# A macaron block on eight cores: the state matrices of its long convolution laid out with channels side by side, and the work around them reordered

## The chip, the cores and the metric

The kernel runs on the eight cores of one Trainium2 chip. Each core computes one of eight sequences by itself; no core waits for another, but all load from the chip's memory at the same time. The metric is the device time of the slowest core in microseconds, as the median of several executions. The five engines of a core are TensorE (PE, with its weight loads as PEld), VectorE (DVE), ScalarE (ACT), GpSimd (POOL) and SyncE (SP), which here issues nearly all transfers.

## The reference

Each core takes a sequence x of 1024 tokens with 128 channels and computes three residual blocks:

```python
x = x + 0.5 * ffn(layernorm(x), W1, b1, W2, b2)       # ternary weights, gelu
x = x + mixer(layernorm(x), ...)
x = x + 0.5 * ffn(layernorm(x), W1, b1, W2, b2)
```

The mixer is where the change lies. It projects to three streams, gives each a causal convolution of three taps, and multiplies two of them; the product runs through a long convolution whose filter is a sum of 16 decaying exponentials per channel:

```python
z = rmsnorm(u, pre_norm_w) @ in_proj_w.T
x2, x1, v = split(conv3(z) + short_b, 3)
h = sum(residues * exp(log_poles * t), states)        # 128 channels, 16 states
xv = x1 * v
y = (causal_conv(xv, h) + xv * D_skip) * x2
y = y @ out_proj_w.T + u
return y + gelu(zm @ l1.T) * (zm @ l2.T) @ l3.T       # zm = rmsnorm(y)
```

## The kernel before

Tokens are handled in four blocks of 256 (NB = 4), channels on 128 partitions. The program of each engine is written out by hand in its own function, in the order in which it runs; engines meet through semaphores only, so an instruction that waits holds all that stand behind it on its engine. Nothing is reordered by a planner.

The long convolution is cut into 32 chunks of 32 tokens (C = NC = 32). Channels are taken in four "quads" of 32, and for each channel index n within a quad the four quads are multiplied at once, by matrices that are zero outside four diagonal blocks. There are three passes of products:

- **State inputs** (L503): `v_mat` holds for each channel the 16 states' decay to the chunk's end times the residue. 64 products in f32 give each chunk's contribution to the states. DVE then runs them through a scan over the chunks (`scan`, L1050), two halves g = 0 and 1.
- **Inside a chunk** (L514): `t_mat` is the filter as a Toeplitz matrix; 96 products in f16, as a high and a low part.
- **From earlier chunks** (L528): `q_mat` holds the decay from the chunk's start, as interleaved high and low f16 parts in f32 cells; 96 products with the states' high part (`state_hi`, ACT, L751) and low part (`state_lo`, DVE, L1056). They add to the same PSUM tile as L514. Their end (`conv_mm`) lets DVE turn the result (`turn_y`, L1070) and gate it with x2 (`gate_y`).

The matrices are filled early. POOL and DVE zero them; ACT, DVE and POOL compute `v_all` (L905 on DVE) and `q_pairs`; SP places the diagonal blocks by DMA from SBUF to SBUF (L306 for v, L320 for q). In the layout before, the state or token index is innermost in a matrix: `v_mat[p, n, s]`, `q_mat[p, m, t]`. A product reads its weights as one contiguous row, but a block to be placed is a run of 16 or 32 elements per channel, 64 or 128 bytes.

Beside this run: `decay_c` (DVE L1025), the decay of one chunk spread over the scan; `ln_shift` (L1028); the three taps of x2, of which the last is done on ACT (`last_tap`, L723) and the other two on DVE (`add_taps`, L1042); `u_sb` (ACT L745); `l12_lo` on POOL (L1292), the low part of the gate's weights. `keep_warm` (L452) issues products of ones whose result nobody reads. Before L528, TensorE waits for `q_placed` and for both scans, issues four such products, and waits for `state_split` and `state_rest` of each half.

## Time and profile before

| | |
|---|---|
| timed runs, median (lowest to highest) | 84.67 us (84.67 to 85.01), 3 runs |
| the profiled execution | 84.24 us |
| its spans, first to last instruction | 79.2 to 82.5 us over the cores; core 5 the longest |
| busy on core 5 | PE 70.0 us (85%), DVE 66.5 (81%), ACT 51.2 (62%), POOL 40.4 (49%) |
| chain that ended last | PE 52%, DVE 22%, issue 10%, POOL 9%, ACT 4% |
| packets moved on core 5 | 12678, of which 10998 under 512 bytes |

The span runs from a core's first to its last instruction; what is measured as time lies a little above it. A busy share says little by itself, since several engines share the work of one stage; the chain of waits says which of them was late. A releaser in square brackets names what ended an engine's idle time, and "issue" there means that the profile shows no wait at all.

### The profile page before, as it was taken

What the parts mean: (1) busy time and instruction counts of PE and PEld (TensorE: products, weight loads), DVE (VectorE), ACT (ScalarE), POOL (GpSimd) and SP (SyncE); (2) the same over time, 40 slices, a digit from 0 to 9 for tenths busy, and PEclk for the clock granted to TensorE, in tenths of its full rate; (3) what the DMA queues carried; (4) which work ended last, traced back from release to release, by engine and by line L of the source; (5) the groups of instructions that cost most, each with busy time, mean ns of one, the idle gap of its engine ahead of it and who ended that gap; (6) DMA issues with size and microseconds to landing.
All of it is one profiled execution on the core that took longest, in us unless ns stands there. A gap on an engine that the chain in (4) does not pass through costs nothing.

```text
span 82.5 us, 2103 instructions; the slowest of 8 cores (79.2 to 82.5 us)
## 1 busy us (share of the span) xinstructions
PE 70.0 (85%) x760; PEld 58.4 (71%) x760; DVE 66.5 (81%) x213; ACT 51.2 (62%) x133; POOL 40.4 (49%) x62
## 2 busy tenths in 40 slices
PE   3872995599999999999699867959989999999960
PEld 2402663289997999799598735759979999679840
DVE  4953999999579998666999398789798988997770
ACT  3816591967287999964969512745360699858700
POOL 6661069857075558979700003690620305976800
PEclk9999999999999999999999999999999999999999
DMA  1379975500000000188121000000000000002203
GB/s 15 84 160 316 375 275 77 62 4 16 0 0 8 0 0 4 19 136 138 31 50 24 0 8 4 0 0 0 0 12 0 0 0 0 0 0 68 68 18 109
DMA packets 12678, 4.29 MB, mean 52 GB/s; under 512 B 10998, under 2 KB 11896, under 8 KB 12668
## 3 DMA queue, kind: packets, MB, share of 16 engines
q1 hardware_dynamic: 12660, 4.15, 20.8%
q8 instruction: 6, 0.10, 0.6%
q10 hardware_dynamic: 8, 0.01, 0.2%
q14 instruction: 4, 0.03, 0.2%
HBM read 3.07 MB, written 0.56 MB: 44 GB/s over the span
## 4 chain that ended last, share of the span: by engine, by line
PE 52%; DVE 22%; issue 10%; POOL 9%; ACT 4%; POOLq 0%; DVEq 0%; ACTq 0%
PE bank L383 10%; PE bank L576 4%; PE bank L334 3%; POOL rstd L1199 3%; PE banks L514 3%; PE bank L412 3%; PE bank L413 3%; PE bank L416 3%; PE banks L355 3%; POOL r_z L1199 3%; DVE bn L819 3%; PE bank L503 2%; PE banks L356 2%; DVE quad_of L966 2%; DVE h_lo L868 2%
## 5 line engine op out<-in xcount | busy, mean ns | idle before, releaser
L1199 POOL TENSOR_TENSOR rstd<-var,mhalf 128x2 f32<-128x2 f32 x12 | 9.2, 763 | 21.7 <-DVE var L833 15.8
L383 PE MATMUL bank<-w_wide,h 128*128 128x128 f32 x64 | 11.9, 315 | 0.0
L651 ACT ACTIVATE h<-banks,small_in 128x256 f32<-128x256 f32 x20 | 8.3, 481 | 3.0 <-PE banks L356 3.0
L383 PEld LDWEIGHTS bank<-w_wide,h 128*128 128x128 f32 x64 | 9.7, 218 | 0.1
L1199 POOL TENSOR_TENSOR r_z<-z_ss,mhalf 128x2 f32<-128x2 f32 x4 | 2.9, 714 | 13.3 <-DVE sq L1091 8.7
L779 ACT ACTIVATE g<-bank 112x256 f32<-112x256 f32 x12 | 4.6, 384 | 6.2 <-PE bank L564 5.5
L842 DVE TENSOR_SCALAR xn<-xres,mv,rstd 128x128 f32<-128x128 f32 x16 | 7.2, 491 | 1.2 <-POOL rstd L1199 0.8
L355 PE MATMUL banks<-xnT_hi,w 128*128 128x256 f16 x24 | 7.1, 325 | 1.1 <-DVE xnT_lo L858 1.0
L452 PE MATMUL bank<-ones_h 128*128 128x256 f16 x29 | 6.3, 362 | 1.3 <-DVE ones_h L959 1.3
L356 PE MATMUL banks<-xnT_lo,w 128*128 128x256 f16 x24 | 7.1, 323 | 0.0
L562 PE MATMUL bank<-zT_hi,l_hi 128*112 128x256 f16 x24 | 6.6, 274 | 0.0
L563 PE MATMUL bank<-zT_lo,l_hi 128*112 128x256 f16 x24 | 6.5, 272 | 0.0
L564 PE MATMUL bank<-zT_hi,l_lo 128*112 128x256 f16 x24 | 6.5, 272 | 0.0
L576 PE MATMUL bank<-mlpw,gg 112*128 112x128 f32 x48 | 6.1, 277 | 0.3 <-DVE gg L1114 0.3
L372 PE MATMUL bank<-w,h_hi 128*128 128x128 f16 x32 | 6.0, 227 | 0.5 <-DVE h_lo L868 0.4
L868 DVE TENSOR_TENSOR h_lo<-h,h_hi 128x256 f16<-128x256 f32 x9 | 5.8, 647 | 0.4 <-ACT h_hi L654 0.3
L576 PEld LDWEIGHTS bank<-mlpw,gg 112*128 112x128 f32 x48 | 5.7, 192 | 0.6 <-DVE gg L1114 0.6
L373 PE MATMUL bank<-w,h_lo 128*128 128x128 f16 x32 | 5.9, 225 | 0.0
L819 DVE BATCH_NORM_STATS2 bn<-xres 128x6 f32<-128x128 f32 x24 | 5.7, 278 | 0.2
L412 PE MATMUL bank<-xinT_hi,wk_hi 128*128 128x256 f16 (+1 forms) x24 | 5.4, 266 | 0.0
L413 PE MATMUL bank<-xinT_hi,wk_lo 128*128 128x256 f16 (+1 forms) x24 | 5.4, 265 | 0.0
L1114 DVE TENSOR_TENSOR gg<-bank,g 112x256 f32<-112x256 f32 x12 | 4.9, 418 | 0.6 <-ACT g L779 0.4
(171 smaller groups left out, 219.8 us busy)
## 6 DMA issues: line engine op xcount, KB each, us to landing
mlpw<-mlp_w SPq DMA_DIRECT2D x1, 592.0 KB, 7.8
mixw<-mix_w SPq DMA_DIRECT2D x1, 576.0 KB, 6.6
t_mat<-impulse_dram SPq DMA_DIRECT2D x4, 128.0 KB, 3.7
out<-xres SPq DMA_DIRECT2D x3, 128.0 KB, 2.1
xres<-x SPq DMA_DIRECT2D x2, 128.0 KB, 4.0
w_raw<-w1t SPq DMA_DIRECT2D x1, 256.0 KB, 5.3
w_raw<-w2t SPq DMA_DIRECT2D x1, 256.0 KB, 5.0
res_rows<-residue_rows SPq DMA_DIRECT2D x1, 256.0 KB, 5.2
```

The lines of the kernel that those rows point to most:

```text
L355: pe.matmul(o, w1[:, cut], xnT_hi[:, n % 2, :], start=True, stop=False)
L356: pe.matmul(o, w1[:, cut], xnT_lo[:, n % 2, :], start=False, stop=True).then_inc(up_done, 1)
L383: pe.matmul(o, h32[:, n % 2, f, cut], w2_wide[:, f - 1 if f else 0, :], start=False, stop=False)
L412: pe.matmul(o, wk_hi[:, k, wc], xinT_hi[:, at.start + k:at.stop + k], start=k == 0, stop=False)
L413: pe.matmul(o, wk_lo[:, k, wc], xinT_hi[:, at.start + k:at.stop + k], start=False, stop=False)
L562: pe.matmul(o, l12_hi[:, m, :], zT_hi[:, i % 2, :], start=True, stop=False)
L576: last = pe.matmul(o, gg[:, i, f, cut], l3[:, f, :], start=f == 0, stop=f == NG - 1)
L651: act.activation(h32[:, n % 2, f, :], ps, ACT.Gelu, bias=bias).then_inc(gelu_done, 1)
L819: last = dve.bn_stats(bn[:, which, t, :], xres[:, t, :])
L842: last = dve.tensor_scalar(dst[:, t, :], xres[:, tile, :], mv[:, which, tile, 0:1], rstd[:, which, tile:tile + 1], ALU.subtract, ALU.mult)
L868: dve.tensor_tensor(h_lo[:, n % 2, f, :], h32[:, n % 2, f, :], h_hi[:, n % 2, f, :], ALU.subtract)\
L1199: return pool.tensor_tensor(dst[:, at], src[:, at], mhalf[:, at], ALU.pow)
```

## The change

Three things are changed together.

The layouts: `q_all`, `q_pairs`, `q_mat` and `v_mat` get the channel index innermost (`q_mat[p, t, m]`, `v_mat[p, s, n]`), and DVE writes v into a new tile `v_cols` of that order. A block to be placed is then one run of 512 elements, 2 KB, per partition. The products' weights become columns with a step: `v_mat[:, :, n]`, `qm_parts[half, :, m, part]`.

The order: on ACT, `last_tap(0)` comes before the last block's `copy_v`. On DVE, the decay copy, one tap of the first half and `ln_shift` come before the last gates; the other tap of the first half comes ahead of `xvT_lo`; both scans and both `state_lo` come ahead of the taps of the second half. On POOL, `l12_lo` moves from between the splits of xvT to behind `state_rest`; TensorE waits for it at the first `gate_up` and not before the projections.

The products of ones: the four ahead of L528 are left out.

```diff
@@ -96,11 +96,11 @@
 
         lp_quads, res_rows = sb("lp_quads", [QUADS, C * S]), sb("res_rows", [P, C * S])
         quad_of = sb("quad_of", [QUADS, P])
-        v_all = sb("v_all", [P, C, S])
-        q_all, q_pairs = sb("q_all", [P, NM, C]), sb("q_pairs", [P, NM, C])
+        v_all, v_cols = sb("v_all", [P, C, S]), sb("v_cols", [P, S, C])
+        q_all, q_pairs = sb("q_all", [P, C, NM]), sb("q_pairs", [P, C, NM])
         h_cols, h_rows = sb("h_cols", [P, C]), sb("h_rows", [P, C])
         impulse = sb("impulse", [P, HW])
-        v_mat, q_mat, t_mat = sb("v_mat", [P, C, HALF]), sb("q_mat", [P, NM, P]), sb("t_mat", [P, C, P])
+        v_mat, q_mat, t_mat = sb("v_mat", [P, HALF, C]), sb("q_mat", [P, P, NM]), sb("t_mat", [P, C, P])
         decay, decay_c = sb("decay", [P, NM]), sb("decay_c", [P, NM, NC])
 
         def parts(t):
@@ -303,7 +303,7 @@
             sp.wait_ge(v_ready, 1)
             for q in range(QUADS):
                 rq = slice(q * C, (q + 1) * C)
-                sp.dma_start(v_mat[rq, :, q * S:(q + 1) * S], v_all[rq]).then_inc(v_placed, 16)
+                sp.dma_start(v_mat[rq, q * S:(q + 1) * S, :], v_cols[rq]).then_inc(v_placed, 16)
             sp.wait_ge(impulse_ready, 1)
             sp.dma_start(impulse_dram[:, :], impulse[:]).then_inc(impulse_stored, 16)
             sp.wait_ge(t_zeroed, ZERO_PIECES)
@@ -317,7 +317,7 @@
             for h in range(2):
                 for q in range(QUADS):
                     rq = slice(h * HALF + q * S, h * HALF + (q + 1) * S)
-                    sp.dma_start(q_mat[rq, :, q * C:(q + 1) * C], q_pairs[rq]).then_inc(q_placed, 16)
+                    sp.dma_start(q_mat[rq, q * C:(q + 1) * C, :], q_pairs[rq]).then_inc(q_placed, 16)
 
             for i in range(NB):
 
@@ -500,7 +500,7 @@
                 for n in interleaved(g):
                     h, m = divmod(n, NM)
                     k = m % (NM // 2) * NC
-                    last = pe.matmul(ps_state[g][h * HALF:(h + 1) * HALF, k:k + NC], v_mat[:, n, :],
+                    last = pe.matmul(ps_state[g][h * HALF:(h + 1) * HALF, k:k + NC], v_mat[:, :, n],
                                      xvT[:, n, :], start=True, stop=True, skip_group_check=True)
                 last.then_inc(state_mm, 1)
 
@@ -516,7 +516,6 @@
 
             pe.wait_ge(q_placed, 16 * 2 * QUADS)
             pe.wait_ge(scanned, 2)
-            keep_warm(ps_warm, 4)
             for g in range(2):
                 pe.wait_ge(state_split, g + 1)
                 pe.wait_ge(state_rest, g + 1)
@@ -525,7 +524,7 @@
                     for part, rhs in ((0, state_hi), (0, state_lo), (1, state_hi)):
                         for h in range(2):
                             half = slice(h * HALF, (h + 1) * HALF)
-                            last = pe.matmul(ps_y[:, h * NM + m, 1:NC], qm_parts[half, m, :, part],
+                            last = pe.matmul(ps_y[:, h * NM + m, 1:NC], qm_parts[half, :, m, part],
                                              rhs[half, before], start=False, stop=True, skip_group_check=True)
             last.then_inc(conv_mm, 1)
 
@@ -552,6 +551,8 @@
                 j = i * NG + f
                 if f == 0:
                     pe.wait_ge(z_lo, i + T4)
+                if j == 0:
+                    pe.wait_ge(mlp_w_ready, 1)
                 if j >= 3:
                     pe.wait_ge(glu_done, j - 2)
                 elif j == 1:
@@ -576,7 +577,7 @@
                         last = pe.matmul(o, gg[:, i, f, cut], l3[:, f, :], start=f == 0, stop=f == NG - 1)
                 last.then_inc(l3_mm, 1)
 
-            pe.wait_ge(mlp_w_ready, 1)
+            pe.wait_ge(mlp_loaded, 16)
             keep_warm(ps_warm, 4)
             project_out(0)
             project_out(1)
@@ -691,7 +692,7 @@
             ffn_split_hi(0)
             weight_sum(1)
             act.wait_ge(q_args, 1)
-            act.activation(q_all[:, :, :].rearrange("p m t -> p (m t)"), q_all[:, :, :].rearrange("p m t -> p (m t)"),
+            act.activation(q_all[:, :, :].rearrange("p t m -> p (t m)"), q_all[:, :, :].rearrange("p t m -> p (t m)"),
                            ACT.Exp).then_inc(q_exp, 1)
             act.activation(warm[:, 1:2], ones_f[:, 0:1], ACT.Gelu)
             ffn_gelu(0, 0)
@@ -732,8 +733,9 @@
                     mix_norm(3)
                 else:
                     split_xvT(i - 2)
+                if i == 2:
+                    last_tap(0)
             split_xvT(NB - 2)
-            last_tap(0)
             split_xvT(NB - 1)
             store_x2(NB - 1)
             last_tap(1)
@@ -901,13 +903,13 @@
 
                 dve.wait_ge(v_exp, 1)
                 dve.wait_ge(residues_loaded, 16)
-                v_flat = v_all[:, :, :].rearrange("p n s -> p (n s)")
-                dve.tensor_tensor(v_flat, v_flat, res_rows[:], ALU.mult).then_inc(v_ready, 1)
+                dve.tensor_tensor(v_cols[:, :, :].rearrange("p s n -> p n s"), v_all[:],
+                                  res_rows[:, :].rearrange("p (n s) -> p n s", s=S), ALU.mult).then_inc(v_ready, 1)
 
             def sum_states():
 
                 dve.wait_ge(v_ready, 1)
-                dve.tensor_reduce(h_cols[:], v_all[:, :, :], AX_X, ALU.add).then_inc(h_summed, 1)
+                dve.tensor_reduce(h_cols[:], v_cols[:, :, :].rearrange("p s n -> p n s"), AX_X, ALU.add).then_inc(h_summed, 1)
 
             def impulse_rows():
 
@@ -1012,25 +1014,12 @@
             gate_xv(1)
             transpose_xv(0)
             transpose_xv(1)
+            dve.wait_ge(decay_exp, 1)
+            dve.tensor_copy(decay_c[:, :, 1:NC], decay[:].unsqueeze(2).to_broadcast([P, NM, NC - 1]))\
+                .then_inc(decay_ready, 1)
             mix_split_lo(3)
             gate_xv(2)
             transpose_xv(2)
-
-            for p in range(NB - 1, PIECES):
-                gate_xv(p)
-            for p in range(NB - 1, PIECES):
-                transpose_xv(p)
-
-            dve.wait_ge(decay_exp, 1)
-            dve.tensor_copy(decay_c[:, :, 1:NC], decay[:].unsqueeze(2).to_broadcast([P, NM, NC - 1]))\
-                .then_inc(decay_ready, 1)
-            dve.wait_ge(ln_rstd, 1)
-            dve.scalar_tensor_tensor(ln_shift[:], mv[:, MIX, :, 0], -1.0, r_ln[:], ALU.mult, ALU.mult)\
-                .then_inc(ln_shift_ready, 1)
-            dve.wait_ge(xvT_split, NB)
-            last_at = slice((NB - 1) * NCB, NB * NCB)
-            dve.tensor_tensor(xvT_lo[:, :, last_at], xvT[:, :, last_at], xvT_hi[:, :, last_at], ALU.subtract)\
-                .then_inc(xvT_rest, 1)
 
             def add_taps(h, *ks):
                 first = h * L // 2
@@ -1043,6 +1032,22 @@
                                              tap_x2[:, k:k + 1], x2T[:, first:first + L // 2], ALU.mult, ALU.add)\
                         .then_inc(x2_second if k == 1 else x2_done, 1)
 
+            add_taps(0, 1)
+            dve.wait_ge(ln_rstd, 1)
+            dve.scalar_tensor_tensor(ln_shift[:], mv[:, MIX, :, 0], -1.0, r_ln[:], ALU.mult, ALU.mult)\
+                .then_inc(ln_shift_ready, 1)
+
+            for p in range(NB - 1, PIECES):
+                gate_xv(p)
+            for p in range(NB - 1, PIECES):
+                transpose_xv(p)
+
+            add_taps(0, 0)
+            dve.wait_ge(xvT_split, NB)
+            last_at = slice((NB - 1) * NCB, NB * NCB)
+            dve.tensor_tensor(xvT_lo[:, :, last_at], xvT[:, :, last_at], xvT_hi[:, :, last_at], ALU.subtract)\
+                .then_inc(xvT_rest, 1)
+
             def scan(g):
                 dve.wait_ge(state_mm, g + 1)
                 dve.wait_ge(decay_ready, 1)
@@ -1056,13 +1061,11 @@
                 dve.scalar_tensor_tensor(state_lo[:, at], state[:, at], 1.0 / STATE_SCALE, state_hi[:, at], ALU.mult,
                                          ALU.subtract).then_inc(state_rest, 1)
 
-            add_taps(0, 1, 0)
             scan(0)
-            add_taps(1, 1)
             scan(1)
             state_lo_part(0)
-            add_taps(1, 0)
             state_lo_part(1)
+            add_taps(1, 1, 0)
 
             def turn_y(p):
 
@@ -1239,8 +1242,8 @@
             def decay_args():
 
                 pool.wait_ge(small_loaded, 16)
-                pool.tensor_tensor(q_all[:], lp_state.unsqueeze(2).to_broadcast([P, NM, C]),
-                                   sm[:, AHEAD:AHEAD + C].unsqueeze(1).to_broadcast([P, NM, C]), ALU.mult)\
+                pool.tensor_tensor(q_all[:], lp_state.unsqueeze(1).to_broadcast([P, C, NM]),
+                                   sm[:, AHEAD:AHEAD + C].unsqueeze(2).to_broadcast([P, C, NM]), ALU.mult)\
                     .then_inc(q_args, 1)
 
             def ffn1_root(i):
@@ -1289,9 +1292,10 @@
             pool.wait_ge(ln_var, NB)
             inverse_root(r_ln, var_ln, slice(0, TILES)).then_inc(ln_rstd, 1)
             split_xvT_lo(0)
-            pool.tensor_tensor(l12_lo[:], l12, l12_hi[:], ALU.subtract).then_inc(mlp_w_ready, 1)
             for i in range(1, NB - 1):
                 split_xvT_lo(i)
+            pool.wait_ge(state_rest, 2)
+            pool.tensor_tensor(l12_lo[:], l12, l12_hi[:], ALU.subtract).then_inc(mlp_w_ready, 1)
 
             def z_root(i):
                 pool.wait_ge(squared, i + 1)
```

On DVE, around the last blocks of the gate and the scans, before (xvT is the turned product of x1 and v; x2T takes the taps):

```order
L955 STREAM_TRANSPOSE xvT<-xv 128x4x32 x2
L1025 COPY decay_c<-decay 128x16x31
L1028 SCALAR_TENSOR_TENSOR ln_shift<-mv,r_ln 128x8
L1032 TENSOR_TENSOR xvT_lo<-xvT,xvT_hi 128x32x8
L1042 SCALAR_TENSOR_TENSOR x2T<-x_raw,small_in,x2T 128x512 x2
L1050 SCALAR_TENSOR_TENSOR state<-decay_c,bank 128x256
L1042 SCALAR_TENSOR_TENSOR x2T<-x_raw,small_in,x2T 128x512
L1050 SCALAR_TENSOR_TENSOR state<-decay_c,bank 128x256
L1056 SCALAR_TENSOR_TENSOR state_lo<-state,state_hi 128x256
L1042 SCALAR_TENSOR_TENSOR x2T<-x_raw,small_in,x2T 128x512
L1056 SCALAR_TENSOR_TENSOR state_lo<-state,state_hi 128x256
```

and now, from the decay copy on (the lines are those of the changed kernel, two to twenty higher or lower):

```order
L1018 COPY decay_c<-decay 128x16x31
L944 TENSOR_TENSOR xinT_lo<-bank,xinT_hi 128x256
L951 SCALAR_TENSOR_TENSOR xv<-bank,small_in,vt 128x256
L957 STREAM_TRANSPOSE xvT<-xv 128x8x32
L1031 SCALAR_TENSOR_TENSOR x2T<-x_raw,small_in,x2T 128x512
L1037 SCALAR_TENSOR_TENSOR ln_shift<-mv,r_ln 128x8
L951 SCALAR_TENSOR_TENSOR xv<-bank,small_in,vt 128x128
L951 SCALAR_TENSOR_TENSOR xv<-banks,small_in,vt 128x128
L957 STREAM_TRANSPOSE xvT<-xv 128x4x32 x2
L1031 SCALAR_TENSOR_TENSOR x2T<-x_raw,small_in,x2T 128x512
L1048 TENSOR_TENSOR xvT_lo<-xvT,xvT_hi 128x32x8
L1055 SCALAR_TENSOR_TENSOR state<-decay_c,bank 128x256 x2
```

The copy, a tap and `ln_shift` moved ahead of the last transposes, and no tap stands between the scans any more; the `state_lo` follow them directly. On SP, where the matrices are placed:

```order
 L299 DMA mlpw<-mlp_w 128x1184
-L306 DMA v_mat<-v_all 32x32x16 x4
+L306 DMA v_mat<-v_cols 32x512 x4
 L308 DMA impulse_dram<-impulse 128x64
 L314 DMA t_mat<-impulse_dram 32x32x32 x4
-L320 DMA q_mat<-q_pairs 16x16x32 x8
+L320 DMA q_mat<-q_pairs 16x512 x8
```

The transfers keep their places in the queue; only the runs they are made of change.

## Rows read from the trace of the kernel before

**Rows 1.** page, DMA queues: packets, MB, share of 16 engines

```profile
q8 instruction: 6, 0.10, 0.6%
```

**Rows 2.** cores: span, mean granted TensorE clock

```profile
core 0: 82.3 us, clock 0.959
...
core 5: 82.5 us, clock 1.000
```

**Rows 3.** chain of waits, core 5: start us, us, engine, line

```profile
40.26 2.06 PE bank L503 x64
42.32 2.50 PE banks L514 x96
...
45.28 0.70 PE banks L528 x48
46.00 0.34 PE banks L528 x14
...
46.58 0.61 PE banks L528 x34
```

**Rows 4.** timeline of core 5, TensorE: start us, us, operands, [idle before <-releaser]

```profile
46.58 0.19 PE L528 MATMUL banks<-state_lo,q_mat 64*128 64x31 f16 x2 [0.23 <-issue]
```

**Rows 5.** timeline of core 1, TensorE

```profile
40.13 0.19 PE L514 MATMUL banks<-xvT_hi,t_mat 128*128 128x32 f16 x1
...
44.40 0.19 PE L528 MATMUL banks<-state_lo,q_mat 64*128 64x31 f16 x2 [0.17 <-issue]
```

**Rows 6.** timeline of core 2, TensorE

```profile
45.63 0.21 PE L528 MATMUL banks<-state_lo,q_mat 64*128 64x31 f16 x2 [1.55 <-issue]
```

**Rows 7.** windows, core 1: length, busy time by engine, PEclk, DMA share, GB/s

```profile
41.50:41.75 0.25, 0.25 (x17) 0.25 (x14) 0.25 (x2) 0.25 (x2) 0.00 (x0) 1.00 0.34 66
```

**Rows 8.** timeline of core 0, TensorE

```profile
44.56 0.61 PE L452 MATMUL bank<-ones_h 128*128 128x256 f16 x4 [1.31 <-DMA q_mat<-q_pairs]
```

**Rows 9.** windows of core 0, columns as in rows 7

```profile
47.20:52.00 4.80, 4.30 (x18) 3.48 (x18) 3.80 (x14) 1.32 (x8) 0.75 (x1) 0.50 0.01 2
```

**Rows 10.** groups by line, TensorE's weight loads: busy, mean ns

```profile
L514 PEld LDWEIGHTS banks<-xvT_hi,t_mat 128*128 128x128 f16 x64 | 2.5, 96 | 0.0
L503 PEld LDWEIGHTS bank<-xvT,v_mat 128*64 128x64 f32 x64 | 2.0, 138 | 1.0 <-issue 1.0
```

**Rows 11.** groups by line, DVE's transposes: busy, mean ns

```profile
L955 DVE STREAM_TRANSPOSE xvT<-xv 128x256 f32<-128x256 f32 x3 | 1.7, 610 | 0.0
L1070 DVE STREAM_TRANSPOSE yT<-banks 128x256 f32<-128x256 f32 x3 | 1.3, 441 | 0.0
L955 DVE STREAM_TRANSPOSE xvT<-xv 128x128 f32<-128x128 f32 x2 | 0.6, 386 | 0.0
L1070 DVE STREAM_TRANSPOSE yT<-banks 128x128 f32<-128x128 f32 x2 | 0.5, 295 | 1.4 <-PE banks L528 1.4
```

**Rows 12.** timeline of core 5, DVE

```profile
10.85 0.69 DVE L905 TENSOR_TENSOR v_all<-v_all,res_rows 128x512 f32<-128x512 f32 x1
...
32.18 1.03 DVE L937 SCALAR_TENSOR_TENSOR mix_shift<-mv,rstd 128x2 f32<-128x2 f32 x1
...
36.49 0.42 DVE L942 TENSOR_TENSOR xinT_lo<-bank,xinT_hi 128x256 f16<-128x256 f32 x1 [0.81 <-ACT xinT_hi L658]
...
38.80 0.35 DVE L949 SCALAR_TENSOR_TENSOR xv<-bank,small_in,vt 128x128 f32<-128x128 f32 x1 [0.75 <-ACT vt L673]
...
39.96 0.40 DVE L1025 COPY decay_c<-decay 128x496 f32<-128x496 f32 x1
```

**Rows 13.** timeline of core 5, POOL

```profile
4.83 0.72 POOL L1199 TENSOR_TENSOR rstd<-var,mhalf 128x2 f32<-128x2 f32 x1 [1.40 <-DVE var L833]
...
11.01 1.22 POOL L1199 TENSOR_TENSOR rstd<-var,mhalf 128x2 f32<-128x2 f32 x1 [4.43 <-DVE var L833]
...
31.92 1.27 POOL L1282 TENSOR_TENSOR q_pairs<-q_all,q_pairs 128x512 f16<-128x512 f32 x1
...
34.91 1.65 POOL L1199 TENSOR_TENSOR r_ln<-var_ln,mhalf 128x8 f32<-128x8 f32 x1
```

## The prediction

> **What bounds the kernel now.** I read the page's chain of waits, the cores' spans, and then the stretch from 40 to 47 us engine by engine. The profiled execution took 84.24 us; its slowest core, core 5, spans 82.5 us, so 1.8 us lie around the span. The three timed runs have a median of 84.67 us, 0.43 us above it. All sums below start from 84.24 us; the 0.43 us are the spread between executions and widen the range.
>
> From 40 us on core 5 the chain is TensorE alone [rows 3]: 64 state products (L503, 2.06 us, 32 ns each), 96 products with t_mat (L514, to 44.82 us), four products of ones, and 96 products with q_mat (L528), of which the first 48 pass in 0.70 us (14.6 ns each) and the last end at 47.19 us. Then the DVE turns the result. Inside L528, after 62 products (48 and 14 in the chain), there is a hole, and what released it is "issue": the engine waited for nothing that the profile shows.
>
> That hole decides what the middle of this change is worth. Core 5 starts the product behind it at 46.58 us, after 0.23 us of "issue" [rows 4]. Core 1 has the same at 44.40 us, core 2 waits 1.55 us in the same way [rows 5, 6]. No semaphore holds them. On core 1 a lone transfer of 66 GB/s for 0.25 us, 16.5 KB, starts between 41.50 and 41.75 us [rows 7]; the instruction queue q8 moved 0.10 MB in 6 packets, 16.7 KB each [rows 1]. So I read the hole as TensorE waiting for its next piece of code. The distance is the useful number: from the first L514 product to the product behind the hole it is 44.40 - 40.13 = 4.27 us on core 1 and, from the chain's 42.32, 46.58 - 42.32 = 4.26 us on core 5. L514 itself is 2.5 us, and 62 products of L528 are 0.9 us: 3.4 us of work in front of code that comes after 4.3.
>
> Core 0, which comes to this stretch earlier, has another limit. TensorE stood 1.31 us for q_mat's placement [rows 8], and its granted clock then was 0.50 from 47.2 to 52.0 us, the 1.2 GHz level [rows 9]. Its span is 82.3 us, only 0.2 us under core 5's [rows 2].
>
> **The change part by part.**
>
> *Placing q in pieces of 2 KB.* The eight transfers carry 16 pieces of 2 KB each instead of 256 of 128 bytes, so I expect them in place before L514 ends on every core. On core 0 this frees 1.31 us; on core 5 nothing, because no wait for q stands between L514 and L528 in its chain. Since core 5 ends last, I take 0 for it; the lower end is -1.3 us, if cores like core 0 decide.
>
> *Four products of ones out, scans ahead of the taps, last_tap earlier.* The state parts that L528 reads now come before L514 ends, as both scans and both state_lo stand ahead of two taps. Taken alone the products could run from 44.82 us for 96 x 14.6 ns = 1.4 us, to 46.2 instead of 47.2 us: -1.0 us. But the code behind product 62 still comes 4.26 us after L514 begins, so the products wait there instead. What remains: without the four products of ones, four products more stand in front of the hole and four fewer behind it, 4 x 14.6 ns = 0.06 us. I take **-0.1 us**, with -1.0 us as the other end.
>
> The Trainium skill's Runtime: NRT & Kernel Launch, section Instruction fetch mechanics, says that code comes in 16 KiB blocks fetched while the block before is executed, and that crossing a block is mostly hidden. The block size agrees with the 16.5 KB above; "hidden" does not agree with the 1.55 us on core 2. By that rule the whole -1.0 us would be kept (case B below).
>
> *v's and q's matrices with channels side by side: TensorE's weights.* The products now load columns that lie 128 bytes apart (v_mat, f32) or 64 bytes apart (q_mat, f16); before, 4 bytes. No load in the trace steps further than 4 bytes: L514 takes 96 ns for 128 f16 columns with that step, L503 138 ns for 64 f32 columns [rows 10]. Nearest is DVE's transpose, which once writes with a step of 128 bytes (L955) and once contiguously (L1070): 610 and 386 ns for 256 and 128 elements against 441 and 295 ns [rows 11], so 1.75 against 1.14 ns per element, 0.61 ns more for a far step. For 64 columns that is 39 ns a load. In L503 loads of 138 ns come every 32 ns, and successive ones go to different halves of the array, so I let two overlap: 19.5 ns x 64 = **+1.25 us**. Ends: 0 (a far step costs a load nothing) and 39 x 64 = +2.5 us (no overlap). L503 lies on the path whole, and everything behind it, the code's arrival too, moves with it.
>
> For q_mat 128 columns give 78 ns a load; a load of 96 ns there comes every 14.6 ns, 6.6 deep, so 11.8 ns a product. The first 66 are hidden by the wait for code (66 x 26 ns + 2.5 us = 4.2 us, against 4.26); the last 30 pay: **+0.35 us**. Ends 0 and 96 x 11.8 = +1.1 us.
>
> On this the Trainium skill's SBUF — State Buffer, section Specifications (TRN2), says that SBUF has 16-byte lines, wants at least two hits a line for full bandwidth, and that each move to a new line costs something. It speaks against this layout, as L955's rows do. [...]
>
> *v_cols.* L905 (0.69 us) now writes 512 elements 128 bytes apart: 512 x 0.61 = 0.31 us more [rows 11, 12]. It is not hidden: POOL's rstd began at 11.01 us, behind L905 (10.85 us), and took 1.22 us where an undisturbed one takes 0.72 [rows 13]: it ended 0.7 us behind L905's end at 11.54. The normalisation of the second block waits for it, and TensorE's chain for that. **+0.31 us**; ends 0 and, with the sum h_cols reading with the same step at the same price, +0.62. I take reading as free, since L1070 reads PSUM with that step at 1.14 ns per element.
>
> *The decay copy moved ahead of mix_split_lo(3).* It goes into 0.81 us of DVE idle time that ends at 36.49 us [rows 12]. But POOL's r_ln runs there until 34.91 + 1.65 = 36.56 us [rows 13]. That the two exclude each other is seen at 32 us: POOL's q_pairs ran from 31.92 for 1.27 us, and DVE's mix_shift, two elements a row, started at 32.18 and took 1.03 us, to the same end. The copy (0.40 us) would wait for r_ln and push mix_split_lo(3) to about 36.9 us, 0.4 later. The 0.75 us of idle time ahead of the gate at 38.80 us would absorb that, but a tap over 512 elements (0.7 us by the contiguous price of rows 11) and ln_shift now stand there, so I get the gate at 36.9 + 0.4 (split) + 0.5 (gate) + 0.6 (transpose, L955) + 0.7 + 0.1 = 39.2 us, 0.4 later. Neighbouring instructions overlap by about 0.1 us, so I take half of it for the last transposes, which L503 waits for: **+0.22 us**. Ends 0 (no exclusion for a copy) and +0.9 (ln_shift then meets POOL's next xvT_lo).
>
> *Taken at nothing:* l12_lo on POOL, now behind state_rest, takes 1.5 us beside the last taps and is read only by the gate products behind the projections; the early v placement; the new wait at gate_up(0). If POOL's l12_lo gets between the last two taps, x2_done comes near 47.1 us and the gate is no later than before; that cover is thin.
>
> **Sum.** 1.25 + 0.35 + 0.31 + 0.22 - 0.10 = +2.0 us. On 84.24 us: **86.2 us**.
>
> **The rivals.**
> *A. A far step costs TensorE nothing.* For it: loads overlap, and a systolic array may be fed one column a cycle from anywhere. Against: L955. Then 0.31 + 0.22 - 0.10 = +0.4, 84.7 us; TensorE now stands some 0.9 us for code, and if its clock then drops as on core 0, I put +0.5 us (a choice: a tenth of the 4.80 us at 0.50 of rows 9, since DVE, ACT and POOL fill most of that stretch), 85.2 us.
> *B. Faster.* The loads cost nothing, DVE's terms are half as large, and either the code comes in time (-1.1 us) or cores held by q decide (-1.3 us). For it: core 0's 1.31 us and its 0.50 clock. Against: the hole on cores 1, 2 and 5, and core 5 at the end without a wait for q. 84.24 - 1.0 + 0.3 = 83.5 us. It decides if the hole's end moves more than 0.8 us nearer to L514's start.
> *C. A larger price.* No overlap of loads: 84.24 + 2.5 + 1.1 + 0.5 = 88.3 us.
>
> **How the numbers follow.** The forecast, with its far-step terms somewhere between half and one and a half of what I took, 85.2 to 87.4 us: 0.48. A: 0.28; 0.18 of that falls within 0.5% of the median before (84.25 to 85.09 us; about what a measurement of this kernel can tell from no change), 0.10 above. B: 0.20, of which 0.02 ends within 0.5%. C: 0.04. So faster 0.18, same 0.18 + 0.02 = 0.20, slower 0.48 + 0.10 + 0.04 = 0.62. The range, 83.9 to 87.6 us, takes in forecast, A and the upper part of B, and leaves out B's lower part and C, some 0.15 together.
>
> **What would show it.** L503's 64 products at about 50 ns instead of 32; L905 near 1.0 us and POOL's rstd behind it at 1.5; the decay copy starting or ending with r_ln near 36.6 us (moved by the early delay); in the q pass a hole of "issue" some 4.2 us after L514's start with no wait for q_mat on any core. The prediction is wrong if L503 stays at 2.06 us (then A or B), or if the q pass runs through without a hole (then B).

## The result and the profile after

The changed kernel takes 87.41 us (median of 4 runs, 86.99 to 88.25), against 84.67 us before (84.04 to 85.01 with the run beside it): a ratio of 1.035 with a 95% interval of 1.023 to 1.047, so slower. Forecast were 86.2 us within 83.9 to 87.6. The way was right and the size too small: the profiled execution took 87.49 us, 3.25 us over the 84.24 before, where the sum had 2.0. (Ratios here and below leave disturbed executions out, so they need not equal the quotient of the medians.)

Core 1 is now the longest. Its chain of waits through the convolution (start us, us, engine and line; L527 is the q pass, L528 before; L539 is the first projection behind it, L540 before):

```profile
40.66 3.73 PE bank L503 x64
44.39 2.50 PE banks L514 x96
46.89 3.04 PE banks L527 x91
49.93 0.97 PE bank L452 x4
50.90 1.05 PE bank L539 x4
...
51.98 0.30 DVE y_sb L1088
```

Beside [rows 3], L503 takes 3.73 us instead of 2.06, L514 the same 2.50, and the q pass runs through in one piece. The hole of [rows 4 to 6] is gone on all eight cores, and so is the wait for q_mat of [rows 8]. The weight loads tell why (groups by line: busy us, mean ns of one):

```profile
L503 PEld LDWEIGHTS bank<-xvT,v_mat 128*64 128x64 f32 x64 | 3.7, 203 | 1.0 <-issue 1.0
L527 PEld LDWEIGHTS banks<-state_hi,q_mat 64*128 64x128 f16 x64 | 3.0, 160 | 0.0
L514 PEld LDWEIGHTS banks<-xvT_hi,t_mat 128*128 128x128 f16 x64 | 2.5, 97 | 0.0
```

The q pass before, on core 5:

```profile
L528 PEld LDWEIGHTS banks<-state_hi,q_mat 64*128 64x128 f16 x64 | 1.4, 93 | 0.3 <-ACT state_hi L751 0.2
```

L514, whose weights did not change, stays at 97 ns, against 96 [rows 10]. L503's loads went from 138 to 203 ns; in the q pass they went from 93 to 160 ns, and each product takes 3.11 us / 96 = 32 ns.

Towards the end of the q pass the granted clock falls (windows of core 1, columns as in rows 7):

```profile
45.80:49.20 3.40, 3.40 (x123) 3.37 (x121) 2.76 (x3) 1.32 (x4) 1.94 (x1) 1.00 0.00 0
49.30:52.60 3.30, 3.28 (x32) 2.22 (x28) 2.05 (x8) 0.40 (x2) 0.00 (x0) 0.50 0.02 5
```

All eight cores have such a stretch at 0.50 (1.2 GHz) there; before, four had one [rows 9], and core 5 none [rows 2].

The 3.2 us by which the longest core's span grew (85.7 against 82.5 us), stage by stage, core 1 after against core 5 before, by the two chains:

| stage | before | after | more |
|---|---|---|---|
| start of L503 | 40.26 | 40.66 | 0.40 |
| L503 | 2.06 | 3.73 | 1.67 |
| L514's start to the q pass's end | 4.87 | 5.54 | 0.67 |
| q pass's end to the span's end | 35.31 | 35.77 | 0.46 |

### The profile page after: what moved, and what is told of

It reads as the page before. It is cut to its first block, busy times and chain, and to the rows that moved or that the text cites. A ratio compares the mean times of both kernels' runs of the same rounds, so it can differ in the third digit from the quotient of the medians.

```text
span 85.7 us, 2096 instructions; the slowest of 8 cores (83.7 to 85.7 us)
## 1 busy us (share of the span) xinstructions
PE 73.3 (86%) x756; PEld 62.0 (72%) x756; DVE 68.4 (80%) x213; ACT 51.2 (60%) x133; POOL 41.6 (49%) x62
## 3 DMA queue, kind: packets, MB, share of 16 engines
HBM read 3.07 MB, written 0.56 MB: 42 GB/s over the span
## 4 chain that ended last, share of the span: by engine, by line
PE 55%; DVE 21%; issue 9%; POOL 9%; ACT 3%; POOLq 0%; DVEq 0%; ACTq 0%
PE bank L383 9%; PE bank L503 4%; PE banks L527 4%; POOL rstd L1202 3%; PE bank L577 3%; PE bank L334 3%; PE banks L355 3%; PE banks L514 3%; PE bank L412 3%; PE bank L416 3%; PE bank L413 3%; DVE bn L821 3%; POOL r_z L1202 3%; PE banks L356 3%; DVE quad_of L968 2%
## 5 line engine op out<-in xcount | busy, mean ns | idle before, releaser
L870 DVE TENSOR_TENSOR h_lo<-h,h_hi 128x256 f16<-128x256 f32 x9 | 5.1, 571 | 0.4 <-ACT h_hi L655 0.3
```

## The experiments

My theory: the far step makes weight loads, and DVE's accesses, dearer, and that is all of the loss. The rival: the new order, or the missing products of ones with the clock, costs it.

### Taking the change apart

`order_only` puts both layouts back and keeps the order; `layout_only` is the kernel before with both layouts; `v_contig` and `q_contig` undo one of them in the changed kernel.

```diff
 # v_contig and order_only
-v_mat = sb("v_mat", [P, HALF, C])   # v_mat[:, :, n], v_cols
+v_mat = sb("v_mat", [P, C, HALF])   # v_mat[:, n, :], v_all in place
 # q_contig and order_only
-q_mat = sb("q_mat", [P, P, NM])     # qm_parts[half, :, m, part]
+q_mat = sb("q_mat", [P, NM, P])     # qm_parts[half, m, :, part]
```

> Both layouts as before; only the new order and the four products of ones left out remain. Theory (the far weight step makes the change slow): L503 takes 2.06 us again, the q pass loads at 93 ns again and stands for code ("issue") after about 66 products, 4.2 to 4.3 us after L514's first; from L503's start to the end of the q pass 6.7 us on a core that does not wait for q_mat; cores that come early wait for q_mat, up to 1.3 us, and more than before as the states come sooner. Time 84.0 to 84.8 us. Rival (the order is what costs: DVE's moved taps, or the clock without the products of ones): 85.5 us or more, with the granted clock at 0.50 after the q pass on most cores, as in the changed kernel.

> Order and products of ones as before; only the layouts of v and q are changed. Theory (far weight step): L503 3.73 us, the q pass about 30 ns a product, together with the DVE write and read of v 0.35 us longer each; 87.0 to 88.0 us, so as slow as the whole change or a little slower, since the states come later. Rival (the order costs): 84.5 to 85.5 us.

> The change with v's layout undone (v_mat, v_all), q's kept. Theory: L503 back from 3.73 to 2.06 us (-1.67), the DVE write and sum of v 0.35 us shorter each, of which POOL's rstd passes on 0.3 to 0.7; the q pass unchanged at about 30 ns a product and no hole, since 66 x 30 ns + 2.4 us = 4.4 us is still over the 4.26 us of the code. Time 85.1 to 85.6 us. Rival (clock: what follows the q pass is slow because TensorE ran dense columns before): the span of what lies behind the q pass changes too, the granted clock stays at 0.50 on fewer cores and the time falls below 84.8 us.

> The change with q's layout undone (q_all, q_pairs, q_mat), v's kept. Theory: loads of the q pass back to 93 ns, the hole of "issue" comes back after about 66 products, 4.2 to 4.3 us after L514's first, so the pass ends some 0.6 us earlier than in the changed kernel and not 1.5; no core waits for q_mat, as L503 makes all late. Time 86.6 to 87.0 us. Rival (no code limit any more, the hole was something else): the pass ends 1.4 us earlier, 86.0 us or less.

Measured, against the kernel before on the same chip:

| kernel | median us | ratio (95%) | L503's start to the q pass's end, us | cores with 0.50 behind it |
|---|---|---|---|---|
| order_only | 84.37 | 0.982 (0.973 to 0.992) | 6.0 to 6.8 | 0 |
| layout_only | 86.75 | 1.031 (1.026 to 1.037) | 9.7 to 9.9 | 6 |
| v_contig (q far) | 85.42 | 1.016 (1.008 to 1.024) | 7.6, with a wait for q_mat to 9.0 | 8 |
| q_contig (v far) | 85.86 | 1.014 (1.005 to 1.022) | 7.8 to 8.6 | 1 |
| changed kernel | 87.41 | 1.035 (1.023 to 1.047) | 9.2 to 9.4 | 8 |

The layouts are the loss: either alone makes the kernel slower, the two together alone nearly as much as the whole change (86.75 us, a little under the 87.0 to 88.0 expected), and without both there is none. Undoing v takes L503's 1.67 us out of the stretch (9.3 to 7.6). Undoing q takes out about 0.9, and brings the hole back as forecast, here on core 1 (timeline, TensorE; the releaser in brackets):

```profile
45.95 0.19 PE L527 MATMUL banks<-state_hi,q_mat 64*128 64x31 f16 x2 [0.70 <-issue]
```

L514 began at 41.76 us there: 4.19 us, as the theory had it. The pass ended 0.86 us sooner behind L514's start than in the changed kernel (4.74 against 5.60), a little more than the 0.6 expected. The time, 85.86 us, fell below the 86.6 to 87.0 and into the rival's 86.0 or less, but the hole, which the rival denied, stands on seven of eight cores.

Where TensorE did not stand long, the clock goes with q's layout on nearly all cores. With q far and v near, core 5 had worked without a gap and at full clock before the fall:

```profile
39.50:45.00 5.50, 5.50 (x195) 5.44 (x193) 3.97 (x5) 3.17 (x9) 1.95 (x1) 1.00 0.05 12
45.20:51.90 6.70, 6.21 (x27) 4.96 (x26) 5.42 (x20) 1.48 (x8) 1.81 (x3) 0.50 0.01 1
```

With v far and q near one core fell; with neither none in order_only, although it too lacks the products of ones, and two of eight in order_again, a second run of the same program. layout_only has the products of ones and falls on six cores. So it is not the missing products; what TensorE did before is 3 us of q products with far weights. Near weights are no safeguard: the four cores that fell in the kernel before had stood 0.77 to 1.55 us for q_mat or at the hole, and in `l12_early` below, with near weights, seven cores fell that had stood 1.09 to 2.30 us. Why the far weights let the clock fall without such a wait, no run shows.

`v_contig` refutes one more step. It places q in 2 KB pieces, and two cores still wait for it, here core 1:

```profile
44.80 0.24 PE L527 MATMUL banks<-state_hi,q_mat 64*128 64x31 f16 x2 [1.03 <-DMA q_mat<-q_pairs]
```

Its eight transfers leave SP as slowly as before and land hardly sooner (core 1, SP's timeline: start us, us; then the group of DMA issues: KB each, median us from issue to landing; first the kernel before, then v_contig):

```profile
33.89 6.01 SPq L320 DMA_DIRECT2D q_mat<-q_pairs  x8
q_mat<-q_pairs SPq DMA_DIRECT2D x8, 32.0 KB, 2.5
```

```profile
36.39 6.14 SPq L320 DMA_DIRECT2D q_mat<-q_pairs  x8
q_mat<-q_pairs SPq DMA_DIRECT2D x8, 32.0 KB, 2.1
```

36.39 + 6.14 + 2.1 = 44.6 us is when q is there. The size of the pieces is thus not what makes it late. The rows point to eight issues of some 0.75 us, one behind the other; no run changed their number. In the changed kernel no core waits for q_mat, because L503 makes TensorE come later.

### Where the price begins

```diff
+def cols32(k, i):   # 64 f32 columns, k cells apart; cols16 likewise, 128 of f16
+    return tf[:, 0:64 * k].rearrange("p (a k) -> p a k", k=k)[:, :, i % k]
+for i in range(24): pe.matmul(half32(i), cols32(4, i), xvT[:, i, :], ...)   # one line for each step
```

> order_only with products behind the end that serve only to measure weight loads: groups of 24 products of 64 f32 columns with steps of 4, 8, 16, 32, 64, 124, 128 and 132 bytes between columns, and of 128 f16 columns with steps of 2, 4, 8, 16, 32, 64 and 128 bytes, each group twice (up and down), with products of ones between. The time of the whole means nothing. Theory A (the price is per line of SBUF): a load grows from 8 bytes on and is level from 16 or 32 bytes; 138 to 203 ns for f32, 93 to 160 ns for f16, and 124, 128 and 132 bytes are alike. Theory B (the price is that of powers of two, the same bank hit each time): 124 and 132 bytes are as cheap as 4, 64 and 128 are the worst. Theory C (it grows with the step): f32 at 128 bytes about twice the surcharge of 64.

The loads (core 5, groups by line; 24 f32 products are 48 instructions, as each makes two passes, and L503's 64 are 32 products). L633 to L647 have f32 steps of 4, 8, 16, 32, 64, 124, 128 and 132 bytes; L677 is 4 bytes once more; L651 to L661 have f16 steps of 4, 8, 16, 32, 64 and 128:

```profile
L633 PEld LDWEIGHTS bank<-xvT,t_mat 128*64 128x64 f32 x48 | 1.5, 138 | 0.2 <-issue 0.2
L635 PEld LDWEIGHTS bank<-xvT,t_mat 128*64 128x64 f32 x48 | 1.5, 138 | 0.2 <-issue 0.2
L637 PEld LDWEIGHTS bank<-xvT,t_mat 128*64 128x64 f32 x48 | 3.0, 216 | 0.2 <-issue 0.2
...
L641 PEld LDWEIGHTS bank<-xvT,t_mat 128*64 128x64 f32 x48 | 2.9, 210 | 0.4 <-issue 0.4
L643 PEld LDWEIGHTS bank<-xvT,t_mat 128*64 128x64 f32 x48 | 2.9, 212 | 0.4 <-issue 0.4
L645 PEld LDWEIGHTS bank<-xvT,t_mat 128*64 128x64 f32 x48 | 3.1, 226 | 0.4 <-issue 0.4
L647 PEld LDWEIGHTS bank<-xvT,t_mat 128*64 128x64 f32 x48 | 2.9, 212 | 0.4 <-issue 0.4
L677 PEld LDWEIGHTS bank<-xvT,t_mat 128*64 128x64 f32 x48 | 2.6, 225 | 0.4 <-issue 0.4
...
L651 PEld LDWEIGHTS bank<-xvT_hi,t_mat 128*128 128x128 f16 x24 | 0.9, 108 | 0.1
L653 PEld LDWEIGHTS bank<-xvT_hi,t_mat 128*128 128x128 f16 x24 | 0.9, 116 | 0.1
L655 PEld LDWEIGHTS bank<-xvT_hi,t_mat 128*128 128x128 f16 x24 | 1.6, 169 | 0.0
...
L659 PEld LDWEIGHTS bank<-xvT_hi,t_mat 128*128 128x128 f16 x24 | 1.6, 172 | 0.0
L661 PEld LDWEIGHTS bank<-xvT_hi,t_mat 128*128 128x128 f16 x24 | 2.3, 214 | 0.1
```

Theory A holds for f32 at full clock, where the first three groups ran (the third at 0.92 of it): nothing at 8 bytes, where A had the load begin to grow, and the whole price at 16. It stays there: L503 in the changed kernel, with 128 bytes at full clock, has 203 ns. The f32 groups from 32 bytes on ran at half clock, and there a step of 4 bytes takes 225 ns too (L677, 2.78 us for the group), so these rows alone say little about B: 124 and 132 bytes take 3.03 us for the group, nearer to 16 bytes (3.10) than to 4, but only 0.25 us apart from it. What speaks against B at full clock is that 128 bytes, its worst step, cost L503 no more than 16 bytes cost here. Two details differ from A: the price is from the start a doubling of the stream (1.5 to 3.0 us for the group), and f16, which ran at half clock up to 4 bytes and at full from 8 to 64, pays once more at 128 bytes (2.3 us).

The Trainium skill's SBUF — State Buffer, section Specifications (TRN2), with its 16-byte lines that want two hits each, puts the threshold just there: two f32 columns share a line at 8 bytes, none at 16. The trace agrees, 138 against 216 ns. For f16, of which two also share a line at 8 bytes, it agrees in part only: in `pairs` below such loads take 114 ns instead of 93.

The same for DVE, 512 elements per partition, all of them from a tile to a tile:

```diff
+dve.tensor_tensor(far(q_all, k), near(v_all, k), near(res_rows, k), ALU.mult)   # k = 1, 2, 4, 8, 32 cells
+dve.tensor_tensor(near(q_all, k), far(v_all, k), near(res_rows, k), ALU.mult)
+dve.tensor_reduce(h_cols[:, 0:k], far(v_all, k), AX_X, ALU.add)
```

> order_only with VectorE instructions behind the end that serve only to be measured: products of two tensors of 512 elements per partition, writing with a step of 4, 8, 16, 32 and 128 bytes, then reading with these steps, then sums over the same; the time of the whole means nothing. Theory A (the same line of 16 bytes as for the weights): 0.65 to 0.70 us up to 8 bytes, about 1.0 us from 16 bytes on, in reading and in writing alike. Theory B (the prediction's: reading is free): only the writes grow. Theory C: the price grows on with the step up to 128 bytes.

Writes at 4, 8, 16 and 128 bytes (L1208, L1209, L1210, L1212), reads at 8, 16 and 128 (L1214, L1215, L1217):

```profile
L1208 DVE TENSOR_TENSOR q_all<-v_all,res_rows 128x512 f32<-128x512 f32 x4 | 2.8, 692 | 1.8 <-DMA out<-xres 1.7
L1209 DVE TENSOR_TENSOR q_all<-v_all,res_rows 128x512 f32<-128x512 f32 x4 | 2.8, 693 | 0.1
L1210 DVE TENSOR_TENSOR q_all<-v_all,res_rows 128x512 f32<-128x512 f32 x4 | 4.3, 1064 | 0.1
...
L1212 DVE TENSOR_TENSOR q_all<-v_all,res_rows 128x512 f32<-128x512 f32 x4 | 4.1, 1027 | 0.1
...
L1214 DVE TENSOR_TENSOR q_all<-v_all,res_rows 128x512 f32<-128x512 f32 x4 | 2.8, 692 | 0.1
L1215 DVE TENSOR_TENSOR q_all<-v_all,res_rows 128x512 f32<-128x512 f32 x4 | 4.3, 1063 | 0.1
...
L1217 DVE TENSOR_TENSOR q_all<-v_all,res_rows 128x512 f32<-128x512 f32 x4 | 4.1, 1023 | 0.1
```

Theory A again, in reading and in writing alike; the sums grow in the same way (686 to 1049 ns between 8 and 16 bytes). The prediction's free read falls.

If the line decides, a layout in pairs of channels pays nothing:

```diff
-v_mat[P, HALF, C], q_mat[P, P, NM]
+v_mat[P, C // 2, HALF, 2], q_mat[P, NM // 2, P, 2]   # weights 8 bytes apart, runs of 128 and 256 bytes
```

> The change with both matrices laid out in pairs: two channels side by side, v_mat[p, n/2, s, 2] and q_mat[p, m/2, t, 2], so that weights lie 8 bytes apart and placed runs are 128 and 256 bytes instead of 2 KB. Theory (the price begins where each weight lies on another line of 16 bytes): L503 2.06 us and 138 ns a load, the q pass 93 to 110 ns a load with a hole of "issue" after product 66 again, the DVE write and sum of v 0.66 to 0.70 us; so all 3 us of the change are gone and the time is that of the order alone, 83.5 to 84.3 us on this chip. Rival (any step over 4 bytes costs in this place, or the order costs): 85.5 us or more.

pairs takes 84.31 us, ratio 0.997 (0.993 to 1.001), where the changed kernel run beside it, `after_again`, has 87.25 us, 1.027 (1.022 to 1.033):

> The changed kernel itself, beside the two on the same chip: 86.7 to 87.8 us, the granted clock at 0.50 after the q pass on seven or eight cores.

```profile
L505 PEld LDWEIGHTS bank<-xvT,v_mat 128*64 128x64 f32 x64 | 2.0, 138 | 1.0 <-issue 1.0
L529 PEld LDWEIGHTS banks<-state_hi,q_mat 64*128 64x128 f16 x64 | 1.7, 114 | 1.5 <-DMA q_mat<-q_pairs 1.5
```

v's loads are at their old 138 ns, DVE's write and sum at 0.69 and 0.66 us, and the loss is gone. q's f16 loads take 114 ns instead of 93, a little over the 93 to 110 expected: its pass without a wait takes 1.77 us (core 6), where near weights take 1.37 (shift_l12 below), so 8 bytes are not free for f16. Holes are back on three cores; four wait for q_mat, 1.3 to 1.6 us, although its runs are twice as long as before.

### What the hole is

The theory that TensorE stands for code makes the hole a matter of how many instructions stand ahead. `shift_code` is order_only with 13 early products of ones cut into 104 narrow ones; order_only ran again beside it as `order_again`.

```diff
-keep_warm(ps_x2, 8)        # 8 products of 256 columns; likewise the 5 further on
+keep_warm(ps_x2, 8, 32)    # 64 products of 32 columns
```

> order_only, with 13 early products of ones of 256 columns cut into 104 of 32 columns: the same columns, 91 instructions more on TensorE ahead of the convolution. Theory (the hole in the q pass is TensorE waiting for its next piece of code): the place of the hole moves by 91 instructions from product 66 to about product 20 of the q pass, and as its piece is then asked for within L503, it is there in time: no idle time of "issue" in the q pass on any core, L514's start to the end of the q pass 4.0 us on every core instead of 4.0 to 4.8. Time: 0 to 0.5 us under order_again, since DVE's last taps end at about the same time. Rival (the hole belongs to these products, their PSUM banks or their operands): it stays at product 66 with 0.2 to 0.8 us.

> The kernel of order_only once more (both layouts as before, new order, four products of ones out), beside the next two. Theory (the order is a gain that the layouts hid): 82.3 to 83.4 us, 1.2 to 2.2% under before, with the granted clock at full level after the q pass. Rival (the first result was chance): within 0.7% of before.

The hole left the q pass on all cores. Counted in the trace, with loads and the sequencer's own instructions, 955 stood ahead of it in order_only, where it comes behind product 66 of the q pass, and 956 in shift_code, where that is within L514 (core 2):

```profile
43.80 0.19 PE L514 MATMUL banks<-xvT_lo,t_mat 128*128 128x32 f16 x1 [0.86 <-issue]
```

It goes with the number and not with the products, as the theory of code has it and the rival does not. It moved by 182 instructions and not by 91, since each product of ones also loads its weights; so it came to stand in another place than expected, and it was not gone: where the code was late, L514 waited instead. The time is 83.11 us, 0.991 (0.987 to 0.995), 0.8 us under order_again, where 0 to 0.5 was expected; order_again 83.90 us, 1.000 (0.994 to 1.005). order_only's 0.982 was not repeated: what the order alone is worth lies between 0 and 1.8% and is not settled.

### What else the order holds

`ones_out` is the kernel before without the four products of ones:

```diff
 pe.wait_ge(scanned, 2)
-keep_warm(ps_warm, 4)
```

> The kernel before with only the four products of ones ahead of the q pass left out. By the prediction's step: the products wait for code 0.06 us less, or on cores that wait for the states or for q_mat nothing changes; 83.9 to 84.5 us. Rival (the products of ones keep the clock up): the granted clock is at 0.50 after the q pass on more than four cores, 84.6 us or more.

84.32 us, 1.004 (0.998 to 1.010): nothing, and two cores fell to 0.50, fewer than before. On six cores the pass waited 0.2 us for state_lo twice instead.

`shift_l12` is shift_code with POOL's l12_lo not held behind state_rest, `l12_early` the same without the shift, `shift_again` a repeat:

```diff
-pool.wait_ge(state_rest, 2)
 pool.tensor_tensor(l12_lo[:], l12, l12_hi[:], ALU.subtract).then_inc(mlp_w_ready, 1)
```

> shift_code, with POOL's l12_lo no longer behind state_rest but directly behind the splits of xvT. Theory (DVE's last two taps take 2.6 us instead of 1.3 because POOL's l12_lo, 1.9 us, runs between them, and in order_only that ends after the q pass): l12_lo runs from about 41.1 to 42.7 us beside the first scan, the taps take 1.3 us together and end ahead of the q pass, and the turn of y starts at its end; 0.3 to 0.6 us under shift_code. Rival: l12_lo now delays the scans by as much, the q pass starts late, and the time is that of shift_code or up to 0.7 us more.

> order_only with POOL's l12_lo directly behind the splits of xvT, without the shift of TensorE's code. If the shorter taps alone make shift_l12 faster than order_only: 82.7 to 83.2 us, like shift_l12. If the hole in the code is what matters: 83.5 to 84.0 us, like order_again, as the turn of y then waits for the q pass, which still stands 0.2 to 0.8 us for code on most cores.

> The kernel of shift_l12 once more, beside l12_early: 82.6 to 83.1 us, 0.7 to 1.8% under before; no idle time of "issue" in the q pass. Rival (chance): within 0.5% of before.

The mechanism is as expected: on core 0 the two last taps take 1.53 us instead of 2.63, and the scans are not delayed. The times are 82.85 us, 0.989 (0.982 to 0.996), for `shift_l12`; 84.37 us, 1.000 (0.993 to 1.008), for `l12_early`, over both of its forecasts, with waits for q_mat of 1.7 to 2.3 us on four cores and holes of 0.6 to 1.6 us on the other four; and 83.92 us, 1.001 (0.997 to 1.005), for `shift_again`. The repeat did not give the gain of the first run, so none is claimed.

`pairs_shift` joins pairs and the shift:

> pairs with the early products of ones in pieces of 32 columns (the shift of shift_code), POOL's l12_lo as in the change. Theory: the hole leaves the q pass; runs of 256 bytes bring q in earlier than runs of 128, so fewer cores wait for it; 82.8 to 83.8 us. Rival: cores still wait for q_mat up to 1.3 us, and the time is that of pairs.

83.91 us, just over the 82.8 to 83.8 expected, 0.985 (0.979 to 0.991), with 6.3 us from L503's start to the q pass's end on six cores and one short wait for q_mat. It is the best ratio against before save that of order_only, but single runs of this size went back to nothing twice above.

## Why the prediction was right or wrong

By the stages above, the 1.2 us that the sum lacked are 0.42 at L503, 0.42 at the q pass and 0.46 behind it, less 0.13 at L503's start.

- **L503, +1.25 us, measured +1.67.** The mechanism, the place and the lack of cover were right; both factors were off. A load grew by 65 ns, not by the 39 that DVE's transposes gave, and 65 / 26 = 2.5 of them overlap, not two (1.67 us / 64 = 26 ns).
- **The q pass, +0.35 us, the step that failed.** It rested on the first 66 products being hidden by the wait for code, 4.2 us of work against 4.26. A product took 32 ns instead of 26, so that 2.50 + 66 x 0.032 = 4.6 us of work passed before the code was needed: no hole, and all 96 products pay. The pass grew by 1.1 us over before's 1.98 us from its first product, hole and all; 0.46 us came back ahead of it, since the products of ones and the wait for the states are gone (2.96 to 2.50 us from L514's start to the pass's). Net +0.67 us, where +0.35 - 0.10 = +0.25 was forecast. The announced hole did not come, and its absence did not mean case B.
- **Products of ones out and scans ahead, -0.1 us.** With near weights it came out as argued where the code is late (order_only, core 1: 4.76 us from L514's start to the pass's end, before 4.87); where it is in time (its cores 0 and 6) the stretch takes 4.02 us.
- **q in 2 KB pieces, 0.** Right for core 5, but the reason given for other cores, in place before L514 ends, is refuted by v_contig. Case B leaned on it.
- **v_cols, +0.31 us.** The write took 1.03 us as forecast, and POOL's rstd behind it 1.48. The sum h_cols was taken as free and costs 0.35 us more (662 to 1008 ns), on the chain of core 1:

```profile
11.33 1.49 POOL rstd L1202
12.82 0.03 issue
12.84 1.26 DVE xn L844 x2
...
15.15 0.93 DVE h_cols L912
```

The wrong step was to carry L1070's read of PSUM over to a read from SBUF.
- **The decay copy, +0.22 us, did not occur.** It ran at once beside r_ln (first DVE, then POOL, core 1):

```profile
35.95 0.39 DVE L1018 COPY decay_c<-decay 128x496 f32<-128x496 f32 x1
...
36.90 0.42 DVE L944 TENSOR_TENSOR xinT_lo<-bank,xinT_hi 128x256 f16<-128x256 f32 x1 [0.55 <-ACT xinT_hi L659]
```

```profile
35.49 1.65 POOL L1202 TENSOR_TENSOR r_ln<-var_ln,mhalf 128x8 f32<-128x8 f32 x1
```

L503 started 0.40 us later; the forecast's 0.53 had other parts, so that the two lie close is chance. Its start varies by some 3 us between cores, so these parts are read from their own rows and not from the sum.
- **The clock, nothing in the sum.** It stood only in rival A, as a price of 0.5 us, and all eight cores fell. The chain of core 1 shows what that cost: four products of ones take 0.97 us and the projection 1.05, and from the q pass's end to y_sb it is 51.98 - 49.93 = 2.05 us. Before, on core 5 at full clock, four products of ones take 0.46 us (ahead of the q pass) and the projection 0.72, and the same way is 48.70 - 47.19 = 1.51 us:

```profile
47.95 0.72 PE bank L540 x4
48.70 0.30 DVE y_sb L1085
```

These 0.54 us more cover the 0.46 us lost behind the pass. Over 15 profiles of this study, the time from the q pass's end to the span's end is 35.6 us on average on the 64 cores that kept the full clock in that stretch, and 36.1 on the 56 that did not, about 0.45 us, though kernels and cores differ in more than the clock.
- **l12_lo.** The thin cover was real: POOL got between the taps, which took 2.65 us and ended at 48.60. As the q pass ended later still, it cost nothing here.

## What to carry to other kernels

Count weights by 16-byte lines: a step of 8 bytes was free for f32 and not quite for f16, one of 16 doubled the load's stream, and DVE's time per element grew by half from the same step on. Before a transfer is cut into larger pieces, read in the trace what makes it late: here its issues took 6 us whether the pieces had 128 bytes or 2 KB. Where one wait hides a cost with 0.06 us to spare, price the case in which it does not as a full case, with what the clock then does.

## What was not expected of the hardware

- Far loads do not run by TensorE's clock. In step_sweep, core 1, the groups up to 98.5 us ran at full clock, those from 133 us on at half (windows; then the timeline of TensorE):

```profile
85.00:98.50 13.50, 13.50 (x212) 12.10 (x210) 0.00 (x0) 0.00 (x0) 0.00 (x0) 1.00 0.01 2
...
133.00:176.00 43.00, 43.00 (x578) 37.04 (x577) 0.00 (x0) 0.00 (x0) 0.00 (x0) 0.50 0.01 2
```

```profile
91.51 1.59 PE L633 MATMUL bank<-xvT,t_mat 128*64 128x32 f32 x48
...
95.68 3.07 PE L637 MATMUL bank<-xvT,t_mat 128*64 128x32 f32 x48
...
151.58 3.10 PE L673 MATMUL bank<-xvT,t_mat 128*64 128x32 f32 x48
...
158.29 1.03 PE L452 MATMUL bank<-ones_h 128*128 128x256 f16 x4
159.25 2.78 PE L677 MATMUL bank<-xvT,t_mat 128*64 128x32 f32 x48
```

With 16 bytes between columns (L637, L673) 3.07 and 3.10 us at either clock, with 4 bytes 1.59 us at full clock (L633) and 2.78 at half (L677).
- Whether DVE and POOL hold each other up differs with the instruction. The decay copy, with one input, ran through r_ln; the taps, with two tensors from SBUF, took 2.65 us beside l12_lo and 1.53 without. The Trainium skill's SBUF — State Buffer, section Who interferes with whom, says that a DVE instruction with two SBUF inputs contends with a GpSimd instruction that reads SBUF; the taps agree, and the copy is no such instruction.
- How late code and q come differs from one execution to the next: with the same program, order_only stood up to 0.77 us for code and never for q_mat, and order_again up to 1.45 us for q_mat.
